# Attention with a sandwich norm and a routed mixture of experts: result stores on ScalarE's queue, a bf16 cast on GpSimd, 2 KB pieces, one gather a step

**Trace summary.** The page is one execution under the profiler, slowest core; times in us unless marked ns, Lnnn a source line. Parts: engine busy times, 40 slices in busy tenths (PEclk is TensorE's granted clock), DMA queues, the critical chain, the costliest instruction groups (busy, mean ns, idle before and its releaser), DMA issues.

```text
span 1909.7 us, 32434 instructions; the slowest of 8 cores (1875.8 to 1909.7 us)
## 1 busy us (share of the span) xinstructions
PE 1238.0 (65%) x10036; PEld 940.7 (49%) x10101; DVE 860.1 (45%) x1793; ACT 698.9 (37%) x1464; POOL 530.5 (28%) x639
## 2 busy tenths in 40 slices
PE   3656755667483876499999999999999970000000
PEld 2545544556462654377767777677777740000000
DVE  3544544444162662123334555445555532555555
ACT  1523433343130222133334444344444431544443
POOL 1322322222100000000123444333333314545552
PEclk9656665665596988799999999999999995555555
DMA  5999998997598998972287978977566669678772
GB/s 137 164 161 162 172 193 186 162 179 150 122 147 163 149 144 123 154 141 70 88 296 222 331 213 259 281 235 219 134 164 180 175 226 315 234 273 283 267 266 108
DMA packets 125288, 365.19 MB, mean 191 GB/s; under 512 B 52864, under 2 KB 53760, under 8 KB 116672
## 3 DMA queue, kind: packets, MB, share of 16 engines
q0 software_dynamic: 41360, 186.44, 48.9%
q1 hardware_dynamic: 83760, 176.68, 28.1%
HBM read 414.16 MB, written 175.11 MB: 309 GB/s over the span
## 4 chain that ended last, share of the span: by engine, by line
PE 43%; DMA 7%; DVE 6%; POOL 6%; issue 5%; ACT 2%; another core or an unknown queue 2%; DVEq 0%; SPq 0%; ACTq 0%; POOLq 0%
PE p_f L1004 26%; PE p_f L1046 13%; DMA s_xt<-hfsp 5%; POOL s_wb L857 3%; PE p_f L1062 2%; DVE s_wb L1453 2%; POOL s_k L843 2%; DMA s_xg<-hnsp,s_tok 1%; DMA s_wb<-oslots,s_sl 1%; ACT s_wb L1172 1%; ACT s_scr L1155 1%; POOL s_wb L875 1%; PE p_f L1018 1%; PE p_f L1027 1%
## 5 line engine op out<-in xcount | busy, mean ns | idle before, releaser
L1004 PE MATMUL p_f<-s_xt,s_wb 128*128 128x256 bf16 x3008 | 359.9, 273 | 0.0
L1004 PEld LDWEIGHTS p_f<-s_xt,s_wb 128*128 128x128 bf16 x3008 | 289.2, 98 | 52.5
L1004 PE MATMUL p_f<-s_xt,s_wsh 128*128 128x256 bf16 x2048 | 247.5, 282 | 101.7 <-DMA s_xt<-hfsp 93.2
L1004 PEld LDWEIGHTS p_f<-s_xt,s_wsh 128*128 128x128 bf16 x2048 | 204.5, 101 | 140.7 <-issue 104.8
L867 POOL TENSOR_TENSOR s_tb<-s_tf,s_pw 128x2 bf16<-128x2 f32 x63 | 44.9, 712 | 695.4 <-DVE s_tf L1394 695.4
L1129 ACT ACTIVATE s_a<-p_f,s_bsel 128x256 bf16<-128x256 f32 x188 | 89.0, 473 | 322.1 <-PE p_f L1004 309.3
L1129 ACT ACTIVATE s_a<-p_f,s_bsh 128x256 bf16<-128x256 f32 x128 | 60.5, 473 | 311.8 <-PE p_f L1004 306.6
L1046 PE MATMUL p_f<-s_wb,s_sf 128*128 128x512 bf16 x705 | 167.3, 379 | 9.4 <-issue 7.5
L1385 DVE SCALAR_TENSOR_TENSOR s_sf<-p_f,s_bsh,s_a 128x256 bf16<-128x256 f32 x128 | 61.7, 483 | 227.8 <-ACT s_a L1129 221.5
L274 POOL TENSOR_TENSOR s_m<-s_m,s_ph 128x1 f32<-128x1 f32 x96 | 66.5, 693 | 312.1 <-DVE s_m L410 200.0
L1385 DVE SCALAR_TENSOR_TENSOR s_sf<-p_f,s_bsel,s_a 128x256 bf16<-128x256 f32 x188 | 90.9, 483 | 133.7 <-ACT s_a L1129 130.6
(11 more groups left out here) (194 smaller groups left out, 1940.4 us busy)
## 6 DMA issues: line engine op xcount, KB each, us to landing
oslots<-s_ob SPq DMA_DIRECT2D x94, 512.0 KB
w13bf<-wexp POOLq DMA_DIRECT2D x16, 2048.0 KB, 26.3
s_x<-x SPq DMA_DIRECT2D x32, 512.0 KB, 7.3
w2b<-wexp POOLq DMA_DIRECT2D x16, 1024.0 KB, 35.3
x2sp<-s_x SPq DMA_DIRECT2D x32, 512.0 KB, 8.6
shsp<-s_ob SPq DMA_DIRECT2D x32, 512.0 KB
s_ob<-shsp SPq DMA_DIRECT2D x22, 512.0 KB
hnsp<-s_hb SPq DMA_DIRECT2D x32, 256.0 KB, 7.8
```

Source lines behind the costliest of these rows:

```text
L1004: mm = t.matmul(ph[:, c0:c0 + GRP], w[:, k * stride + it * 128:k * stride + it * 128 + 128], x[:, k * GRP:(k + 1) * GRP], start=(k == 0), ...
```

**Old kernel.**

| | us |
|---|---|
| median of 3 runs | 1926.36 (1908.98 to 1926.58) |
| the profiled execution | 1911.25, span of its slowest core 1909.7 |
| attention, about | 0 to 510 of the span |
| shared expert, about | 510 to 980 |
| routed experts, about | 980 to 1570 |
| combine, about | 1570 to 1910 |

**Reference program.**

```python
def step(carry, inp):                       # linear attention, one head of 64
    S, z = carry
    q_t, k_t, v_t = inp
    S = S + k_t[:, :, None] * v_t[:, None, :]
    z = z + k_t
    o_t = jnp.einsum('bij,bj->bi', S, q_t)
    denom = jnp.maximum(jnp.sum(z * q_t, axis=-1, keepdims=True), 1e-06)
    return ((S, z), o_t / denom)
...
def _lmlp(x, W1, b1, W3, b3, W2, b2):
    a = jax.nn.silu(_llinear(x, W1, b1)[..., 1:])
    s = a * _llinear(x, W3, b3)[..., 1:]
    h = jnp.concatenate([_time(s), s], axis=-1)
    return _llinear(h, W2, b2)
def _lresnet(x, y, w):
    z = x + w * y
    inner = -z[..., :1] ** 2 + jnp.sum(z[..., 1:] ** 2, -1, keepdims=True)
    return jnp.sqrt(C) * z / jnp.sqrt(jnp.clip(-inner, EPS))
...
# 16 experts of 511, the best 2 of each token, in the experts' order
y, _ = jax.lax.scan(step, y0, (We1, be1, We3, be3, We2, be2, w_te.T, hit_te.T))
z = _lmlp(xt, Ws1, bs1, Ws3, bs3, Ws2, bs2)      # the shared expert, 1023 wide
out = _lresnet(y, z, 1.0)
...
x = x + _layernorm(attn(_layernorm(x)))
x = x + _layernorm(ffn(_layernorm(x)))
```

**Modification.** In attention the transposed rows (s_fm, f32) are cast to bf16 by GpSimd into a new buffer, s_fb, and stored from SyncE's queue; before, a transfer on GpSimd's queue cast them on the way. s_x has 8 buffers and not 7, and SyncE issues the loads of x one tile later, ahead of the store of hnsp. In the shared stage the rows of a group are loaded as whole rows of 2 KB and no longer in pieces of 256 bytes, TensorE reads them in that layout, there are three buffers (the third in s_xg), and the copies of b2 in DRAM are issued two per group. In the combine ScalarE's queue issues the stores of the output, the four gathers of a group are issued in four steps, the roots of the rows' times come two steps earlier, and VectorE's first operation on a group and ScalarE's scaling one step earlier.

```diff
--- before.py
+++ after.py
@@ -19,7 +19,7 @@
 NT = T // 128
 GRP = 256
 NB = 47
-NX = 7
+NX = 8
 NSLOT = NB * GRP
 NSTR = 3
 STR_OFF = (0, 16, 32)
@@ -218,6 +218,7 @@
         s_of = sta("s_of", [64, 2 * 128], BF16)
         s_h32 = sta("s_h32", [128, 2 * D], F32)
         s_fm = sta("s_fm", [128, 2 * D], F32)
+        s_fb = sta("s_fb", [128, 2 * D], BF16)
         s_sq1 = sta("s_sq1", [128, 2 * D], BF16)
         s_bn = sta("s_bn", [128, 2 * 12], F32)
         s_m = sta("s_m", [128, 8 * 16], F32)
@@ -242,7 +243,7 @@
                                                sema("v_v2"), sema("g_r2"))
         v_hn, g_hb, p_trd, s_fmd, p_gtd, v_lg = (sema("v_hn"), sema("g_hb"), sema("p_trd"), sema("s_fmd"),
                                                   sema("p_gtd"), sema("v_lg"))
-        p_g1, v_sm, v_wo = sema("p_g1"), sema("v_sm"), sema("v_wo")
+        p_g1, v_sm, v_wo, g_fb = sema("p_g1"), sema("v_sm"), sema("v_wo"), sema("g_fb")
 
         def xs(i):
             return s_x[:, (i % NX) * D:(i % NX + 1) * D]
@@ -300,8 +301,9 @@
                     if 0 <= j - 5:
                         i = j - 5
                         g.wait_ge(s_fmd, i + 1)
-                        g.dma_start(out=d_hf[i * 128:(i + 1) * 128, :],
-                                    in_=two_of(s_fm, i, D)).then_inc(hf_st[i % 2], 16)
+                        if i >= 2:
+                            g.wait_ge(hf_st[i % 2], 16 * (i // 2))
+                        g.tensor_copy(out=two_of(s_fb, i, D), in_=two_of(s_fm, i, D)).then_inc(g_fb, 1)
                 for j in range(NX):
                     g.wait_ge(st_x2[j], 16 * len(range(j, NT, NX)))
                 g.wait_ge(hn_st[0], 16 * (NT // 2))
@@ -329,17 +331,25 @@
                                   (s_tab[:, 768:1024], d_iota), (s_col, d_col), (s_blocks, d_blocks),
                                   (s_part, d_part), (s_bexp, d_bexp), (s_bsh, d_bsh)):
                     y.dma_start(out=dst[:, :], in_=srcc).then_inc(ld_const, 16)
-                for i in range(NT):
-                    y.wait_ge(v_x2, i + 1)
-                    y.dma_start(out=d_x2[i * 128:(i + 1) * 128, :], in_=xs(i)).then_inc(st_x2[i % NX], 16)
-                    y.wait_ge(g_hb, i + 1)
-                    y.dma_start(out=d_hn[i * 128:(i + 1) * 128, :],
-                                in_=two_of(s_hb, i, D)).then_inc(hn_st[i % 2], 16)
-                    if i + NX < NT:
+                for j in range(NT + 1):
+                    if j < NT:
+                        y.wait_ge(v_x2, j + 1)
+                        y.dma_start(out=d_x2[j * 128:(j + 1) * 128, :], in_=xs(j)).then_inc(st_x2[j % NX], 16)
+                    if 1 <= j and j - 1 + NX < NT:
+                        i = j - 1
                         y.wait_ge(st_x2[i % NX], 16 * (i // NX + 1))
                         y.wait_ge(s_sxd, i + 1)
                         y.wait_ge(v_hn, i + 1)
                         load(i + NX)
+                    if j < NT:
+                        y.wait_ge(g_hb, j + 1)
+                        y.dma_start(out=d_hn[j * 128:(j + 1) * 128, :],
+                                    in_=two_of(s_hb, j, D)).then_inc(hn_st[j % 2], 16)
+                    if 1 <= j:
+                        i = j - 1
+                        y.wait_ge(g_fb, i + 1)
+                        y.dma_start(out=d_hf[i * 128:(i + 1) * 128, :],
+                                    in_=two_of(s_fb, i, D)).then_inc(hf_st[i % 2], 16)
 
             @block.vector
             def _(v):
@@ -506,7 +516,7 @@
                         s.wait_ge(p_trd, i + 1)
                         if i >= 2:
                             s.wait_ge(p_gtd, i - 1)
-                            s.wait_ge(hf_st[i % 2], 16 * (i // 2))
+                            s.wait_ge(g_fb, i - 1)
                         s.activation(out=two_of(s_fm, i, D), in_=p_tr[:, :], func=AF.Copy).then_inc(s_fmd, 1)
                     if 0 <= j - 1 < NT:
                         exponentials(j - 1)
@@ -689,7 +699,7 @@
     r_v, r_s, r_p, r_oh_v, r_iv_p, r_end = (sem("r_v"), sem("r_s"), sem("r_p"), sem("r_oh_v"), sem("r_iv_p"),
                                             sem("r_end"))
     w13_ld, w2_ld = [sem("w13_ld%d" % j) for j in range(NSTR)], [sem("w2_ld%d" % j) for j in range(NSTR)]
-    xg_ld, xs_ld, b2_ld, b2_st = [sem("xg_ld%d" % j) for j in range(3)], two("xs_ld"), sem("b2_ld"), sem("b2_st")
+    xg_ld, xs_ld, b2_ld, b2_st = [sem("xg_ld%d" % j) for j in range(3)], [sem("xs_ld%d" % j) for j in range(3)], sem("b2_ld"), sem("b2_st")
     xtr_mm, xe_v = sem("xtr_mm"), sem("xe_v")
     o_st = [sem("o_st%d" % j) for j in range(4)]
     r_ld, x2_ld, sh_ld, out_st = [[sem("%s%d" % (k, c)) for c in range(3)]
@@ -703,6 +713,11 @@
                   [sem("cb_g%d" % c) for c in range(3)])
     g_pw, small_v = sem("g_pw"), sem("small_v")
 
+    def group_rows(u):
+
+        j = (u + 1) % 3
+        return s_xt[:, j * 2048:(j + 1) * 2048] if j < 2 else s_xg[:, 4 * D:6 * D]
+
     def is_sh(u):
         return u < E0
 
@@ -767,11 +782,11 @@
 
         return [(i % 3, i // 3, name) for i in range(T // GRP) for name in at.get(k - PER * i, ())]
 
-    ON_V = {1: ("q",), 3: ("z2",), 5: ("d2",), 6: ("z3",), 8: ("v3",), 9: ("v4",), 10: ("sc",), 12: ("out",)}
-    ON_S = {2: ("scale",), 4: ("sq2",), 7: ("sq3",), 11: ("x2",)}
-    ON_G = {0: ("t",), 1: ("c1",), 4: ("h",), 5: ("c2",), 8: ("c3",), 9: ("rs",)}
-    ON_Y = {7: ("sh",), 12: ("out",)}
-    NSTEP = PER * (T // GRP - 1) + 13
+    ON_V = {0: ("q",), 3: ("z2",), 5: ("d2",), 6: ("z3",), 8: ("v3",), 9: ("v4",), 10: ("sc",), 12: ("out",)}
+    ON_S = {1: ("scale",), 4: ("sq2",), 7: ("sq3",), 11: ("x2",), 13: ("st",)}
+    ON_G = {-2: ("t",), 0: ("c1",), 4: ("h", "r0"), 5: ("c2",), 6: ("r1",), 7: ("r2",), 8: ("c3", "r3"), 9: ("rs",)}
+    ON_Y = {7: ("sh",), 13: ("out",)}
+    NSTEP = PER * (T // GRP - 1) + 14
 
     def group_of(c, i):
         return 3 * i + c
@@ -827,6 +842,8 @@
             def load_tokens(n):
                 if n >= 3:
                     g.wait_ge(xtr_mm, n - 2)
+                elif n == 2:
+                    g.wait_ge(pair_mm, pair(NPRE - 3, 7) + 1)
                 b = slot_block(n)
                 for q in range(2):
                     o = ((n % 3) * 2 + q) * D
@@ -848,16 +865,16 @@
                     g.tensor_tensor(out=k2(c, K_A), in0=k2(c, K_C1), in1=s_wl[:, a:a + 2],
                                     op=ALU.mult).then_inc(cb_g[c], 1)
 
-            def load_rows(c, i):
+            def load_row(c, i, m):
+
                 if i:
                     g.wait_ge(cb_v[c], nth(CB_V, i - 1, "z2"))
-                for q in range(2):
-                    a = 2 * group_of(c, i) + q
-                    for j in range(2):
-                        g.indirect_dma_start(
-                            out=rows(c, q, j), out_offset=None, in_=d_o,
-                            in_offset=bass.IndirectOffsetOnAxis(ap=s_sl[:, j * NT + a:j * NT + a + 1], axis=0),
-                            ).then_inc(r_ld[c], 16)
+                a = 2 * group_of(c, i) + m // 2
+                g.indirect_dma_start(
+                    out=rows(c, m // 2, m % 2), out_offset=None, in_=d_o,
+                    in_offset=bass.IndirectOffsetOnAxis(
+                        ap=s_sl[:, (m % 2) * NT + a:(m % 2) * NT + a + 1], axis=0),
+                    ).then_inc(r_ld[c], 16)
 
             def time_root(m):
 
@@ -904,17 +921,19 @@
             for q in range(4):
                 g.wait_ge(o_st[q], 16 * len(range(q, 2 * C0, 4)))
             for c in range(3):
-                load_rows(c, 0)
-            for k in range(NSTEP):
+                for m in range(4):
+                    load_row(c, 0, m)
+            for k in range(-2, NSTEP):
                 for c, i, name in steps(k, ON_G):
                     if name == "t":
                         row_times(c, i)
                     elif name == "h":
                         shared_times(c, i)
+                    elif name in ("r0", "r1", "r2", "r3"):
+                        if i + 1 < count_of(c):
+                            load_row(c, i + 1, int(name[1]))
                     else:
                         root(c, i, name)
-                    if name == "c2" and i + 1 < count_of(c):
-                        load_rows(c, i + 1)
             for c in range(3):
                 g.wait_ge(out_st[c], 32 * count_of(c))
 
@@ -922,14 +941,12 @@
         def _(y):
             def load_group(u):
 
-                if u >= 2:
-                    y.wait_ge(pair_mm, pair(u - 2, nit(u - 2) - 1) + 1)
-                x = s_xt[:, (u % 2) * 2048:(u % 2 + 1) * 2048].rearrange("p (k n) -> p k n", k=8)
+                if u >= 3:
+                    y.wait_ge(pair_mm, pair(u - 3, nit(u - 3) - 1) + 1)
                 for q in range(2):
                     a = (2 * u + q) * 128
-                    y.dma_start(out=x[:, :, q * 128:(q + 1) * 128],
```

(47 more changed lines are left out.)

**Forecast.** Up to the last expert block, nearly full DMA engines and waits for single transfers were taken to bound it. 1926 - 115 (ahead of the experts) - 39 (combine) = 1772 us; predicted 1775 us, range 1715 to 1860.

**Outcome.** Faster: a run takes 3.3% less time than it did.

The changed kernel takes 1855.51 us (median, 1853.19 to 1872.65), and the kernel before 1926.47 us: ratio 0.967, 95% interval 0.9601 to 0.9738. The forecast was 1775 us, with a range from 1715 to 1860. The time lies at the upper edge of the range, and the gain, 71 us, is less than half of the 151 us that were forecast.

The account below looks back on a forecast made before the run.

Parts of the forecast that it names:

- 115 us: Ahead of the experts: time counted as saved over the likeliest case, with the first expert block at some 800 to 850 us.
- the two stages: Up to 980 us: DMA 0.86 busy in 0:550 and 0.76 from 550, yet engines wait for single transfers.
- ScalarE's 105.8 us for the casting store: Before the experts: seven times ScalarE can't write s_fm, its earlier tile's store stuck, presumably behind conversions on GpSimd's queue.
- TensorE's 93.2 us for groups' rows: Shared stage: four loads of groups hold TensorE for 93.2 us; pieces eight times longer, three ahead, were to help.
- cheaper casts and longer pieces take 80 us off: Both stages up to 980 us: estimated cut of 80 us in the 800 us of busy DMA time.
- the 800 us of busy transfer time: Both stages before the experts: 0.86 x 550 + 0.76 x 430 = 800 us of 980 with DMA busy.
- 800 to 850 us: Forecast start of the first expert block, from reduced busy DMA time at a share of 0.85 to 0.9.
- a share of 0.85 to 0.9: Up to the first expert block: assumed DMA busy share, used to turn reduced busy time into 800 to 850 us.
- The copies of b2: Shared stage: rows of b2 standing in front of the third group are spread; no size of its own given.
- The combine: Gathers and time roots move off the chain, 4.5 us; 2.6 us a group taken for 15 groups: 39 us.
- The way to slower: GpSimd's cast, 1 us a tile, delays roots; x loads wait for stores; conversions stay limit: 1950 us; slower 0.04.
- that the conversions stay the limit: Ahead of the experts: part of the strongest way to slower, 1950 us; no size of its own.

**Why the prediction was wrong, and the direction right.**

The main cause of the shortfall is that the gain ahead of the experts came to 21 us and not 115 us (experts start at 960 us and not 981, medians over the cores). The shared stage is bound by moving the conversions of expert weights from f32 to bf16, and these the change left as they were and where they were. Shown: with the conversion of W1 and W3 of the last eight experts left out, the stretch from the first shared group to the first expert block fell from 483 to 395 us and the waits for transfers in it from 105 to 9 us. With all the work kept and the conversions issued over eleven groups and not over the first eight, it fell to 426 us and the kernel to 1799.15 us (ratio 0.9333, against 0.967 for the change). For attention, whose transfers are 0.91 busy with the other eight conversions, the same is likely but no run tests it. That the time, 1855.51 us, still lies in the range of 1715 to 1860 us owes nothing to the working: no bound of it was worked out from the conversions.

1. **That the two stages wait for transfers: right.** ScalarE's 105.8 us for the casting store and TensorE's 93.2 us for groups' rows were there, and the change removed all of the first and half of the second. But a wait names the transfer that happened to come last while the engines were full, not what filled them. GpSimd then waited 78.5 us for the store of the normalized rows, and VectorE 63.5 us for stores of the shared expert's results.

2. **The step that failed: "cheaper casts and longer pieces take 80 us off" the 800 us of busy transfer time.** That was not read from anything, and the 115 us that it was to bring ahead of the experts don't even follow from it: 980 - 115 = 865 us lies outside the 800 to 850 us that it gave. Measured, the busy time did not fall: up to the first expert block it was 0.91 x 488 + 0.95 x 301 + 0.49 x 186 = 821 us, where the forecast had 720. With the 256-byte pieces put back alone the kernel took 1857.14 us, ratio 0.9644 (0.9568 to 0.972), beside 0.967 (0.9601 to 0.9738) with 2 KB pieces, and 28672 packets more changed the queue's share from 28.2% to 28.3%, some 2 us. The Trainium skill, page "DMA: Bandwidth & Descriptors", section "Specifications", gives 512 B or more as the size for line rate. Here that rule shows no effect on the time, and there was little to win: the loads of groups are 8.4 MB of the queue's 168 MB, at its average rate an estimated 26 us of engine time in all. The 8 MB of casting stores that left the software queue took 21 us off its busy time over the span (48.9% of 1909.7 us to 49.3% of 1851.7 us), and the hardware queues gained 26 us.

3. **What filled the engines was not sized at all.** The forecast put no price on a conversion. Seven of them take 209 us of all 16 engines in the 301 us from the first shared group to the last conversion, 30 us each, and took 183 us of 295 us before; the loads, stores and copies beside them bring the busy time to 286 us (0.95). This part takes 295 us on the median core with the change and 296 us without. Leaving out the 2 MB of W1 and W3 took 24 us of busy time off per expert. The forecast allowed a share of 0.85 to 0.9 in total, and did not ask at what group the last conversion is issued: behind it come eight groups, 171 us before (21.4 us a group) and 185 us after, with transfers half idle, 0.53 and 0.49. So the time ahead of the experts is what the bunched conversions need, with what moves beside them, plus eight groups, and not total transfers over a share.

4. **Attention, right in sign, and partly given back.** It got 34 us shorter, and the shared stage 13 us longer. The store of the transposed rows off GpSimd's queue is some 19 us of the 34: with the casting store put back alone, attention took 498 us and not 479. But the shared stage then took 12 us less, for a reason that stays open, and the whole kernel 1862.33 us, ratio 0.9693 (0.9632 to 0.9754), no measurable loss. Moving a store to another queue doesn't take it away from the engines that the conversions fill. The Trainium skill, page "DMA: Bandwidth & Descriptors", section "Issuing engines are not separate DMA queues", says that transfers of SyncE, ScalarE and GpSimd run on the same 16 DMA engines and interleave. The traces agree: with W1 and W3 of the last eight conversions, which GpSimd issues, left out, the loads that SyncE issues landed after 4.3 us and not 65.6 us (medians up to the last conversion).

5. **The copies of b2: taken for a gain, and a loss.** The forecast counted it as good that they no longer stand in front of the third group. With the copies issued together again the kernel took 1822.58 us, ratio 0.9493 (0.944 to 0.9546): this part of the change costs between 14 us (by the stages) and 34 us (by the ratios). The likely way, not shown by itself, is that issuing two of them between the stores held SyncE for up to 28.46 us, while VectorE waited for a store; but two loads held it for 26.77 us too.

6. **The combine: right in cause and size.** Forecast 39 us, measured 44 us (339.7 to 295.5), and 42 us with this part alone on the kernel before (ratio 0.9794, 0.9694 to 0.9893). The issue of four gathers in a row went from 18.5% of the chain to 4.8%, 18.9 us a group became 15.0 us, and 0.72 busy transfers became 0.86; waits for gathered rows are now 21.6% of the chain. Whether the transfers now bound this stage wasn't tried.

7. **The way to slower** (GpSimd's cast in the path of the roots) did not come: attention got shorter, though the cast takes 1.04 us a tile and not about the time of the issue that it replaces (0.58 us). Its second half, that the conversions stay the limit, did, and was given too little weight. In hindsight, as a case of its own it would have read: 0 to 20 us ahead of the experts and 39 us in the combine, 1867 to 1887 us, nearer to the 1855.51 us that came than 1775.

**What to carry to other kernels.**

Where DMA engines are over 0.9 busy for hundreds of microseconds, list what they move with a price for each, read from the queue's share or measured by leaving one out, before counting any wait as gain: waits for single transfers only tell who came last. Look where the transfers are idle as well. A background job tied to the first steps of a stage, with idle engines behind it, is worth spreading up to its deadline, and that gave more (the kernel's ratio went from 0.967 to 0.9333, some 65 us) than all work on its victims (21 us ahead of the experts). One such place is left untried: as the shared stage starts, between the eighth conversion (issued at 425 us) and the ninth (at 518 us), the transfers are 0.3 busy in the slice from 463 to 509 us. While the engines are full, an issuing engine can be held for tens of microseconds (28.46 us by two copies, 26.77 us by two loads), so what frees a buffer is better not issued behind something that can wait.

**What the runs showed of the hardware that I had not expected.**

The conversion from DRAM to DRAM is dear: leaving out 4 MB of f32 read and 2 MB of bf16 written took 24 us of busy time off all 16 engines, with eight cores doing it at a time, and a whole conversion (3 MB written) takes 26 us of them in the kernel before and 30 us in the changed one. The profile's 133 to 145 GB/s in these stretches, beside 286 GB/s in the combine, are the same thing seen from the other side; a conversion counts there with the bytes that it writes. The busy time of a transfer is thus no fixed amount of work: it grows with what runs beside it, and so can't simply be subtracted. And with those engines full, loading the groups in 256-byte pieces took no more time than in 2 KB ones. Whether it is the memory, the cast, or both that makes the conversion dear wasn't tried.
